# The prologue of a Mamba-and-FFN kernel on one core: cumulative sums on TensorE, scale tables loaded by blocks of 32 partitions, the time-step chain earlier

## The chip, the core and the metric

The kernel runs on one core of a Trainium2 chip. The metric is the device time of one execution in microseconds. TensorE multiplies matrices, VectorE, ScalarE and GpSimd work on tiles in SBUF and PSUM, and SyncE mostly issues transfers. Each engine runs its own instructions in the order in which they are written, and waits on semaphores for the others.

## The reference

```python
xn = _layernorm(x)                                   # x: 1024 x 512
out = x + mamba(xn) + ffn(xn)
# mamba: 128 heads of 64, 8 groups with a state of 128
gate, xBC, dt = split(xn @ in_proj_w.T)
xBC = silu(causal_conv4(xBC) + conv_b)               # x, B, C
dt  = softplus(dt + dt_bias);  Adt = -exp(A_log) * dt
A_cumsum = cumsum(Adt) within each chunk of the sequence
Y = (C B^T * exp(A_cumsum[i] - A_cumsum[j])) (x dt)  # inside a chunk
  + C state * exp(A_cumsum)                          # state: decayed sum over earlier chunks
y = rmsnorm_by_group((Y + D x) * silu(gate)) * norm_w;  mamba = y @ out_proj_w.T
# ffn: weights quantised in groups of 32 inputs and back again
q  = clip(round(w / scale + zp), 0, 15);  ffn = xn @ ((q - zp) * scale).T + bias
```

## The kernel before

The kernel works in chunks of 128 positions (8 chunks) and in pairs of heads (64 pairs, 8 for each group). Every product that needs the precision of float32 is made from three matmuls of high and low parts (`w_hi`, `w_lo`, `xn_hi`, `xn_lo`); ScalarE makes the high parts (`split_hi`) and GpSimd the low parts (`split_lo`).

A prologue comes first, and then a loop over 8 groups and 64 pairs, in which TensorE is hardly ever idle. The order is written out by hand for each engine; nothing schedules it. The prologue does the following.

- SyncE loads the scales, x, the weights of the time step (`DT0`) and of the first pair (`X0`) and small parameters, all on one queue. VectorE takes the reciprocal of the scales (L620), SyncE writes it to DRAM (L207), waits for it, and then loads for each quarter `kt` of the FFN the weights and three tables of 128 x 512: inverse scales, zero points, scales (`load_ffn`, L212 and L216). Each table is four rows, every row repeated for 32 partitions in one transfer. The B and C weights of group 0 stand in the queue behind the second quarter.
- VectorE makes the layernorm (L624 to L631). TensorE transposes it (L859) and projects dt, X, B and C in that order (`project`, L831).
- The time step: VectorE adds the bias and takes the absolute value (L652, L653), ScalarE makes `te` = exp(-|v|) (L451), its logarithm and a second exponential (L459, L461), and VectorE closes the softplus with three passes (L661 to L663), multiplies by A (L664) and runs eight scans of 128 columns (L667), the cumulative sums by chunk, heads on the partitions.
- From these sums ScalarE makes eight decays, one for each chunk (L478), the decay at the end of a chunk (L480) and exp of the sums (L482). Four tables are turned by TensorE, positions to the partitions (`turn_table`, L901 and L903), and VectorE copies each into `tt`, the vectors of all pairs (`keep`, L691). SyncE writes sums, exp of the sums and `tt` to DRAM, from where the loop reads them (L229, L239, L242).
- The FFN: GpSimd quantises (L317, L319), ScalarE rounds and clips by four passes (`round_ffn`, L420 to L426), GpSimd dequantises (L324, L326), ScalarE and GpSimd split the result (L430, L333). TensorE runs eight tiles of twelve matmuls (`ffn_tile`, L885), VectorE adds them to `acc` (L697). Behind the last of these additions the loop begins.

Of the kernel before, what the change touches and what calls it, by code (L numbers as in the profile page):

```python
# [5 lines left out]
P = 128  # L6
# [36 lines left out]
def mamba_ffn_kernel(nc, x, w_in, conv_par, dt_bias, a_log, d_pairs, norm_w, w_out, w_ffn, b_ffn, q_scale, q_zp, out):  # L43
    with ExitStack() as ctx:
# [3 lines left out]
        def sem(name):  # L48
# [15 lines left out]
        xT = [sb(f"xT{s}", [P, SEQ]) for s in range(2)]  # L64
        b_T = sb("b_T", [P, SEQ])
        c_T = sb("c_T", [P, SEQ])
        b_nat = sb("b_nat", [P, NCH, STATE])
        g_T = sb("g_T", [P, SEQ])
# [31 lines left out]
        ffn_st = [[ys[:, 4224 + (3 * s + j) * HID:4224 + (3 * s + j + 1) * HID] for j in range(3)] + [zs[:, s * HID:(s + 1) * HID]]  # L100
                  for s in range(2)]
        ffn_st.append([xT[1][:, 0:HID], xT[1][:, HID:], b_nat[:, 0:CPB, :].rearrange("p c n -> p (c n)"),
                       b_nat[:, CPB:, :].rearrange("p c n -> p (c n)")])
        ffn_st.append([g_T[:, 0:HID], g_T[:, HID:], st[:, 0:CPB, :].rearrange("p c n -> p (c n)"), c_T[:, HID:]])
# [36 lines left out]
        ffn_quant, ffn_round, ffn_deq = sem("ffn_quant"), sem("ffn_round"), sem("ffn_deq")  # L141
# [34 lines left out]
        def _(sp):  # L176
            sp.dma_start(inv_raw[:, :], q_scale.rearrange("g (a o) -> (g a) o", o=INV_W)).then_inc(scale_in, 16)
            x_tiles = x.rearrange("(i p) k -> p i k", p=P)
            for i in range(0, 8, 4):
                sp.dma_start(acc[:, i:i + 4, :], x_tiles[:, i:i + 4, :]).then_inc(x_in[i // 4], 16)  # L180
# [45 lines left out]
            sp.wait_ge(dt_step, 16)
# [816 lines left out]
```

## Time and profile before

| | us |
|---|---|
| median of 3 runs | 1687.32 (1686.87 to 1687.69) |
| the profiled execution | 1686.69 |
| its span, first to last instruction | 1684.9 |
| TensorE busy, share of the span | 1629.1, 97% |
| VectorE, ScalarE, GpSimd busy | 1259.8, 1018.0, 811.7 |

A busy share is a mean over the prologue and the loop, which have different limits. The span is cut at the last addition of the FFN to tell them apart.

### The profile page before, as it was taken

Reading aid. Unit: us, or ns where it says so; the run is one execution under the profiler, and the core shown is the slowest. Engines: PE = TensorE matmul, PEld = TensorE weight load, DVE = VectorE, ACT = ScalarE, POOL = GpSimd, SP = SyncE. Lnnn points to the kernel's source line nnn. Section 1 sums busy time; section 2 is a strip of 40 time slices with the busy share of each in tenths; the row PEclk is TensorE's granted clock in tenths of the full one; section 3 lists DMA queues with packets and bytes.
Section 4 is the critical chain, followed back from the end, with each engine's and each line's share of the span. In section 5 each row is a group of like instructions: output and inputs, shape, how many; then the busy total and the mean of one; then the engine's idle time right before and its main releaser. Section 6 shows DMA issues by size and latency. Waiting matters only on the chain.

```text
span 1684.9 us, 33695 instructions
## 1 busy us (share of the span) xinstructions
PE 1629.1 (97%) x9952; PEld 1382.8 (82%) x9952; DVE 1259.8 (75%) x2261; ACT 1018.0 (60%) x2002; POOL 811.7 (48%) x510
## 2 busy tenths in 40 slices
PE   3599999999999999999999999999999999999999
PEld 3488888888888888888888888888888888888887
DVE  4778875788748886588757887488865887578873
ACT  3537763677627774477636776277744776367751
POOL 2906662267605674066613675056730666136750
PEclk9699999999999999999999999999999999999999
DMA  5153432235213442034312342134420343123411
GB/s 162 31 144 105 125 88 48 57 103 123 60 37 95 111 110 65 18 106 121 88 47 62 98 132 58 31 98 108 115 59 22 105 121 86 47 62 98 132 42 50
DMA packets 96653, 141.98 MB, mean 84 GB/s; under 512 B 36096, under 2 KB 36096, under 8 KB 96512
## 3 DMA queue, kind: packets, MB, share of 16 engines
q1 hardware_dynamic: 96640, 141.82, 31.4%
q8 instruction: 6, 0.10, 0.0%
q14 instruction: 7, 0.06, 0.0%
HBM read 136.43 MB, written 5.34 MB: 84 GB/s over the span
## 4 chain that ended last, share of the span: by engine, by line
PE 92%; DVE 4%; SPq 1%; DMA 1%; ACT 1%; issue 1%; POOL 0%; DVEq 0%; ACTq 0%; POOLq 0%
PE ps L831 44%; PE ps L1004 21%; PE ps L971 7%; PE ps L960 6%; PE ps L947 6%; PE ps L935 4%; PE ps L885 1%; DVE y_lo L790 1%; PE ps L850 1%; DMA xT<-q_scale_dram 1%; PE ps L988 1%; DVE b_T L614 1%; SPq L216 1%; DVE em L667 1%; PE ps L841 0%
## 5 line engine op out<-in xcount | busy, mean ns | idle before, releaser
L307 POOL TENSOR_TENSOR w_lo<-w_raw,w_hi 128x512 fp32r<-128x512 f32 x150 | 196.4, 1312 | 689.5 <-ACT w_hi L401 668.3
L831 PE MATMUL ps<-xn_hi,w_hi 128*128 128x512 f32 x1184 | 482.2, 407 | 20.7 <-POOL w_lo L307 20.7
L831 PE MATMUL ps<-xn_hi,w_lo 128*128 128x512 f32 x1184 | 463.9, 392 | 0.0
L831 PE MATMUL ps<-xn_lo,w_hi 128*128 128x512 f32 x1184 | 462.5, 391 | 0.0
L513 ACT ACTIVATE ps<-rows,vec 128x128 f32<-128x128 f32 x1024 | 308.9, 353 | 76.7 <-DVE ys L778 45.4
L614 DVE SCALAR_TENSOR_TENSOR xT<-ps,cpar,xT 128x512 f32<-128x512 f32 (+3 forms) x390 | 291.3, 747 | 9.2
L831 PEld LDWEIGHTS ps<-xn_hi,w_hi 128*128 128x128 f32 x1184 | 223.7, 189 | 62.4 <-issue 22.8
L831 PEld LDWEIGHTS ps<-xn_hi,w_lo 128*128 128x128 f32 x1184 | 223.0, 188 | 49.4
L831 PEld LDWEIGHTS ps<-xn_lo,w_hi 128*128 128x128 f32 x1184 | 224.1, 189 | 40.3
L790 DVE TENSOR_TENSOR y_lo<-ys,y_hi 128x512 fp32r<-128x512 f32 x128 | 105.5, 829 | 167.0 <-ACT y_hi L553 167.0
L553 ACT ACTIVATE y_hi<-ys 128x512 fp32r<-128x512 f32 x128 | 78.9, 628 | 220.5 <-PE ps L1004 219.7
L1004 PE MATMUL ps<-wo_hi,y_hi 128*128 128x512 f32 x512 | 203.1, 397 | 5.4 <-DVE y_lo L790 5.4
L1004 PE MATMUL ps<-wo_hi,y_lo 128*128 128x512 f32 x512 | 199.6, 390 | 0.0
L1004 PE MATMUL ps<-wo_lo,y_hi 128*128 128x512 f32 x512 | 199.5, 390 | 0.0
L778 DVE SCALAR_TENSOR_TENSOR ys<-xT,vec,ps 128x1024 f32 x64 | 82.0, 1281 | 126.4 <-PE ps L971 126.4
L370 POOL TENSOR_TENSOR ys<-ys,yoff 128x896 f32 x64 | 136.4, 2131 | 69.5 <-DVE ys L778 69.5
L373 POOL TENSOR_TENSOR ys<-ys,zs 128x1024 f32 x64 | 154.4, 2412 | 17.1 <-POOL ys L370 17.1
L743 DVE SCALAR_TENSOR_TENSOR em<-ps,g_T 128x1024 f32<-128x1024 f32 x128 | 156.2, 1220 | 6.6 <-ACT ps L513 1.6
L383 POOL TENSOR_TENSOR sqs<-sqs,ysq 128x1024 f32<-128x1024 f32 x64 | 153.4, 2397 | 7.9 <-POOL ysq L379 5.4
L759 DVE SCALAR_TENSOR_TENSOR st<-st,vec,ps 128x64 f32<-128x64 f32 x768 | 152.9, 275 | 2.2
L401 ACT ACTIVATE w_hi<-w_raw 128x512 fp32r<-128x512 f32 x150 | 93.1, 626 | 79.1 <-DMA w_raw<-w_in_dram 79.1
L379 POOL TENSOR_TENSOR ysq<-ys 128x512 f32 x128 | 130.5, 1040 | 14.3 <-POOL ys L373 14.3
(144 smaller groups left out, 2389.7 us busy)
## 6 DMA issues: line engine op xcount, KB each, us to landing
w_raw<-w_in_dram SPq DMA_DIRECT2D x150, 256.0 KB, 3.4
yoff<-exp_cumsum SPq DMA_DIRECT2D x128, 224.0 KB, 3.6
rows<-cumsum_rows SPq DMA_DIRECT2D x64, 256.0 KB, 3.8
wo_raw<-w_out_dram SPq DMA_DIRECT2D x64, 256.0 KB, 2.6
rows<-cumsum_rows SPq DMA_DIRECT2D x64, 192.0 KB, 3.9
rows<-cumsum_rows SPq DMA_DIRECT2D x64, 128.0 KB, 3.9
rows<-cumsum_rows SPq DMA_DIRECT2D x64, 64.0 KB, 4.1
pair_vectors<-ys SPq DMA_DIRECT2D x1, 2112.0 KB, 7.7
```

Source lines behind the costliest of these rows:

```text
L307: eng.tensor_tensor(w_lo[slot][:, :], w_raw[slot][:, :], w_hi[slot][:, :].bitcast(F32), ALU.subtract).then_inc(lo_ready[slot], 1)
L370: eng.tensor_tensor(y_off, y_off, yoff[:, CH:], ALU.add).then_inc(y_summed, 1)
L373: eng.tensor_tensor(y, y, zs[:, :], ALU.mult).then_inc(y_gated, 1)
L379: ins = eng.tensor_tensor(ysq[:, half * HALF:(half + 1) * HALF], yh, yh, ALU.mult)
L383: eng.tensor_tensor(sqs[:, :], sqs[:, :], ysq[:, :], ALU.add).then_inc(sq_added, 1)
L513: ins = eng.activation(fy[:, cs].rearrange("p (b i) -> p b i", b=SUB), rows[:, :, h, c, :], ACT.Exp, bias=v[:, NEG_ACS + 2 * c + h:NEG_ACS ...
L614: eng.scalar_tensor_tensor(out=dst[:, lo:hi], in0=src[:, lo - k:hi - k], scalar=cp[:, TAPS - 1 - k:TAPS - k], in1=dst[:, lo:hi], op0=ALU.m ...
L743: eng.scalar_tensor_tensor(out=em[:, h, :], in0=fy, scalar=1.0, in1=g_T[:, :], op0=ALU.min, op1=ALU.mult).then_inc(m_ready, 1)
L759: eng.scalar_tensor_tensor(out=st[:, c, hs], in0=st[:, c - 1, hs], scalar=v[:, DEC + 2 * c + h:DEC + 2 * c + h + 1], in1=fn[:, c * CH + h ...
L790: eng.tensor_tensor(y_lo[half][:, :, :], src, y_hi[half][:, :, :].bitcast(F32), ALU.subtract).then_inc(y_lo_ready, 1)
L831: ins = eng.matmul(dst[:, h, :], w[slot][:, kt * P:(kt + 1) * P], a[:, kt, h * HALF:(h + 1) * HALF], start=(kt == 0 and n == 0), stop=(kt ...
L1004: ins = eng.matmul(ps_a[:, i % 2, :], a[half][:, k, :], w[:, ws], start=(n == 0), stop=(n == 23))
```

## The change

Nothing in the loop is changed but one wait of SyncE that always holds there. In the prologue:

- The weights `DT0` and `X0`, `dt_bias`, A (now as a row for all partitions, `a_row`) and the write of the inverse scales go to ScalarE's queue. x comes in eight transfers, each with a semaphore.
- The tables of all four quarters stand in one tile each (`ffn_inv`, `ffn_z`, `ffn_s`), loaded by four transfers: a block of 32 partitions, for each partition the four rows of the four quarters. To make room, `xT[1]` and `c_T` become one tile `xc`, and `b_nat` and `g_T` one tile `bg`.
- The cumulative sum is a product with a triangular matrix. TensorE transposes dt, VectorE multiplies by A, and TensorE makes the sums from `mask` in both layouts (`sum_rows`, and `sum_table(mask)`), the sums of what follows in a chunk from `after`, and the chunk's whole sum from `ones`. The scans, the decays by chunk and `turn_table` go.
- Rounding of two quarters goes to VectorE (`clip_ffn`). GpSimd quantises all quarters, then dequantises all. The splits of the B and C weights come ahead of the last two quarters.

```diff
+        xc = sb("xc", [P, 2, SEQ])
+        bg = sb("bg", [P, 2, SEQ])
...
+            for i in range(8):
+                sp.dma_start(acc[:, i, :], x_tiles[:, i, :]).then_inc(x_in[i], 16)
...
+            def load_scales(dst, src, landed):
+
+                by_block = src.rearrange("(k j) o -> j k o", k=KT)
+                for j in range(P // QUANT_GROUP):
+                    rows_j = slice(j * QUANT_GROUP, (j + 1) * QUANT_GROUP)
+                    sp.dma_start(dst[rows_j, :, :], by_block[j].unsqueeze(0).to_broadcast([QUANT_GROUP, KT, HID])).then_inc(landed, 16)
+
+            load_ffn(0)
+            sp.wait_ge(inv_out, 16)
+            load_scales(ffn_inv, inv_d, inv_in)
+            load_scales(ffn_z, q_zp, zp_in)
+            load_w(0, B0, 1)
+            load_w(1, C0, 1)
+            load_ffn(1)
+            load_scales(ffn_s, q_scale, scale_in)
+            load_ffn(2)
+            load_ffn(3)
...
-            sp.wait_ge(dt_act, 4 + NCH + 2)
+            sp.wait_ge(dt_act, 5)
             sp.dma_start(ecs_d, zs[:, :]).then_inc(scratch_out, 16)
 
-            sp.wait_ge(vec_kept, 6)
+            sp.wait_ge(dt_step, 12)
+            sp.wait_ge(vec_kept, 2)
+            sp.wait_ge(dt_act, 7)
             sp.dma_start(vec_d, tt).then_inc(scratch_out, 16)
...
             quantise(0)
             quantise(1)
+            split_lo(0, 1)
+            split_lo(1, 1)
             quantise(2)
+            quantise(3)
+            pool.wait_ge(ffn_quant, 8)
+            eng.memset(rows[:, :, :, :, :], FAR).then_inc(mask_step, 1)
             dequantise(0)
...
+            for slot, row in ((0, DT0), (1, X0)):
+                nc.scalar.dma_start(w_raw[slot][:, :], w_in[row * P:(row + 1) * P, :]).then_inc(raw_in[slot], 16)
...
+            eng.activation(tt.rearrange("p (q v) -> p q v", v=VEC)[:, :, DEC:DEC + 16].rearrange("p q (c h) -> p q c h", h=2),
+                           ft.rearrange("p (c q h) -> p q c h", c=NCH, h=2), ACT.Exp).then_inc(dt_act, 1)
...
+            def clip_ffn(kt):
+                w = ffn_w[kt]
+                dve.wait_ge(ffn_quant, kt * 2 + 2)
+                eng.tensor_scalar(w, w, ROUND, ROUND, ALU.add, ALU.max).then_inc(ffn_clip, 1)
+                dve.wait_ge(ffn_clip, (kt - 2) * 2 + 1)
+                eng.tensor_scalar(w, w, ROUND + QUANT_MAX, ROUND, ALU.min, ALU.subtract).then_inc(ffn_clip, 1)
...
-            step(eng.tensor_scalar(e0, dt, exp_a[:, 0:1], -1.0, ALU.mult, ALU.mult))
-            for c in range(NCH):
-                cs = slice(c * CH, (c + 1) * CH)
-                eng.tensor_tensor_scan(em[:, 1, cs], ones[:, :], em[:, 0, cs], 0.0, ALU.mult, ALU.add).then_inc(dt_step, 1)
...
+            def turn_dt():
+                pe.wait_ge(dt_step, 7)
...
+            def sum_rows():
+                pe.wait_ge(dt_step, 9)
+                pe.wait_ge(const_ready, 3)
+                for c in range(NCH):
+                    ins = eng.matmul(ft[:, c * CH:(c + 1) * CH], xw[:, c, :], mask[:, :], start=True, stop=True)
+                ins.then_inc(vec_turned, 1)
+
+            def sum_table(which):
+                for half in range(2):
+                    ins = eng.matmul(ps_t[:, half, :], which[:, :], xw[:, half * CPB:(half + 1) * CPB, :].rearrange("p c h -> p (c h)"),
+                                     start=True, stop=True)
+                ins.then_inc(vec_turned, 1)
+
+            pe.wait_ge(dt_step, 1)
+            project(ps_a, 1, 1, (0,))
+            turn_dt()
+            project(ps_a, 1, 1, (1,))
+            sum_rows()
             for i in range(8):
                 ffn_tile(i)
-                if i < 2:
-                    turn_table(2 + i)
+                if i == 0:
+                    pe.wait_ge(dt_step, 10)
+                    sum_table(mask)
+                if i == 1:
+                    pe.wait_ge(dt_step, 11)
+                    sum_table(after)
+                if i == 2:
+                    pe.wait_ge(dt_act, 6)
+                    sum_table(ones)
```

ScalarE, from the split of B's weights (`w_hi0`) to the first exponential of the time step (`xs`, which `te` lies in), before:

```order
L401 ACTIVATE w_hi0<-w_raw0 128x512 [waits lo_ready0,proj0,raw_in0]
L420 ACTIVATE ys<-ys 128x512 [waits ffn_quant]
L422 ACTIVATE ys<-ys,quant_bias 128x512 [waits ffn_round]
L424 ACTIVATE ys<-ys,quant_bias 128x512 [waits ffn_round]
L426 ACTIVATE ys<-ys 128x512 [waits ffn_round]
L430 ACTIVATE wo_hi<-ys 128x512 [waits ffn_deq]
L451 ACTIVATE xs<-em 128x1024 [waits dt_step]
L453 ACTIVATE exp_a<-dtb 128x1 [waits par_in]
```

The same stretch now:

```order
L410 ACTIVATE w_hi0<-w_raw0 128x512 [waits lo_ready0,proj0,raw_in0]
L410 ACTIVATE w_hi1<-w_raw1 128x512 [waits lo_ready1,proj1,raw_in1]
L462 ACTIVATE a_row<-a_row 128x128 [waits dt_in]
L435 ACTIVATE ys<-ys 128x512 [waits ffn_quant]
L437 ACTIVATE ys<-ys,quant_bias 128x512 [waits ffn_round]
L439 ACTIVATE ys<-ys,quant_bias 128x512 [waits ffn_round]
L441 ACTIVATE ys<-ys 128x512 [waits ffn_round]
...
L467 ACTIVATE xs<-em 128x1024 [waits dt_step]
```

The rows left out are a second rounding run. The high part of a quarter (L430), which waits for a dequantised quarter, no longer stands ahead of the exponential; the split of C's weights (`w_hi1`), which waits for the X projection (`proj1`), now does.

VectorE, from the closing passes of the softplus (`sqs` holds dt) to the first table of sums, before:

```order
L661 TENSOR_TENSOR xw<-xw,ysq 128x1024 [waits dt_act]
L662 TENSOR_TENSOR xw<-yoff,xw 128x1024 [waits dt_step]
L663 SCALAR_TENSOR_TENSOR sqs<-em,xw 128x1024 [waits dt_step]
L664 TENSOR_SCALAR em<-sqs,exp_a 128x1024 [waits dt_step]
L667 SCALAR_TENSOR_TENSOR em<-ones,em 128x128 [waits dt_step]
L667 SCALAR_TENSOR_TENSOR em<-ones,em 128x128 x7
L686 COPY ys<-dpar 128x64 [waits dt_step]
L687 COPY ys<-dpar 128x64
L614 SCALAR_TENSOR_TENSOR xT0<-ps,cpar0,xT0 128x512 [waits tap_first]
L614 SCALAR_TENSOR_TENSOR xT0<-ps,cpar0,xT0 128x512 [waits taps] x2
L691 TENSOR_SCALAR ys<-ps 128x64x16 [waits vec_turned]
```

The same stretch now:

```order
L674 TENSOR_SCALAR ys<-ys 128x512 [waits ffn_quant]
L676 TENSOR_SCALAR ys<-ys 128x512 [waits ffn_clip]
...
L682 TENSOR_TENSOR xw<-xw,zs 128x1024 [waits dt_act]
L683 TENSOR_TENSOR xw<-yoff,xw 128x1024 [waits dt_step]
L684 SCALAR_TENSOR_TENSOR sqs<-em,xw 128x1024 [waits dt_step]
L621 SCALAR_TENSOR_TENSOR xT0<-ps,cpar0,xT0 128x512 [waits tap_first,dt_step]
L621 SCALAR_TENSOR_TENSOR xT0<-ps,cpar0,xT0 128x512 [waits taps] x2
L694 SCALAR_TENSOR_TENSOR xw<-ps,a_row 128x1024 [waits vec_turned]
L696 TENSOR_SCALAR ys<-ps 128x64x16 [waits dt_step]
L697 MEMSET sqs 128x1024 [waits dt_step]
```

The eight scans are gone from behind the closing passes; four clipping passes (two are left out here) stand ahead of them, and the product with A comes behind TensorE's transposes.

## Rows read from the trace of the kernel before

**Rows 1.** The loop, busy us of each engine (count), granted clock, DMA share, GB/s

```profile
200.00:1600.00 1400.00, 1395.30 (x8627) 1186.29 (x8626) 1065.05 (x1946) 872.66 (x1737) 684.89 (x419) 1.00 0.31 83
```

**Rows 2.** TensorE in order of time: start us, duration us, [idle before <-releaser]

```profile
32.65 0.39 PE L831 MATMUL ps<-xn_hi,w_lo 128*128 128x512 f32 x1
...
50.08 0.77 PE L831 MATMUL ps<-xn_hi,w_hi 128*128 128x512 f32 x1 [17.04 <-POOL w_lo L307]
...
61.30 0.76 PE L831 MATMUL ps<-xn_hi,w_hi 128*128 128x512 f32 x1 [3.64 <-POOL w_lo L307]
...
74.87 1.97 PE L901 MATMUL ps<-ident,em 128*128 128x128 f32 x8 [6.45 <-DVE em L667]
79.54 1.94 PE L901 MATMUL ps<-ident,sqs 128*128 128x128 f32 x8 [2.70 <-DVE ys L691]
...
89.33 1.95 PE L903 MATMUL ps<-ident,dec_end 128*128 128x128 f32 x16
```

**Rows 3.** The chain that ended last, 0 to 130 us: start, duration, what

```profile
29.89 13.58 DMA xT<-q_scale_dram
...
63.97 10.85 DVE em L667 x8
...
91.28 11.17 PE ps L885 x48
```

**Rows 4.** Three stretches, columns as in rows 1; the last two are DMA share, GB/s

```profile
8.00:9.00 1.00, 0.00 (x0) 0.00 (x0) 1.00 (x3) 0.00 (x0) 0.00 (x0) 1.00 1.06 404
38.00:49.00 11.00, 0.00 (x0) 0.00 (x0) 0.00 (x0) 1.35 (x3) 5.30 (x5) 0.50 0.26 102
120.00:124.00 4.00, 3.68 (x24) 3.00 (x23) 3.96 (x11) 2.84 (x4) 1.28 (x1) 1.00 0.72 151
```

**Rows 5.** VectorE in order of time, columns as in rows 2

```profile
9.58 2.47 DVE L624 BATCH_NORM_STATS2 bn_raw<-acc 128x6 f32<-128x512 f32 x4 [0.32 <-DMA acc<-x_dram]
...
14.96 3.74 DVE L631 TENSOR_SCALAR ys<-acc,bn_out,rs 128x512 f32<-128x512 f32 x8
...
28.96 1.22 DVE L653 SCALAR_TENSOR_TENSOR em<-em 128x1024 f32<-128x1024 f32 x1
...
53.01 2.32 DVE L614 SCALAR_TENSOR_TENSOR xT<-ps,cpar,xT 128x511 f32<-128x511 f32 x3
...
57.87 2.17 DVE L662 TENSOR_TENSOR xw<-yoff,xw 128x1024 f32<-128x1024 f32 x1
60.07 2.17 DVE L663 SCALAR_TENSOR_TENSOR sqs<-em,xw 128x1024 f32<-128x1024 f32 x1
...
110.64 0.69 DVE L697 TENSOR_TENSOR acc<-ps,acc 128x512 f32<-128x512 f32 x1 [1.45 <-PE ps L885]
```

**Rows 6.** ScalarE in order of time, a rounding run and the logarithm

```profile
26.92 0.63 ACT L420 ACTIVATE ys<-ys 128x512 f32<-128x512 f32 x1 [3.93 <-POOL ys L319]
27.59 0.72 ACT L422 ACTIVATE ys<-ys,quant_bias 128x512 f32<-128x512 f32 x1
...
51.09 1.28 ACT L459 ACT_TABLE_LOAD   x1
52.38 1.06 ACT L459 ACTIVATE yoff<-xs 128x1024 f32<-128x1024 f32 x1
```

**Rows 7.** GpSimd, beside L662 and L663, and beside the scans

```profile
58.91 2.24 POOL L307 TENSOR_TENSOR w_lo<-w_raw,w_hi 128x512 fp32r<-128x512 f32 x1
...
67.91 1.27 POOL L326 TENSOR_TENSOR g_T<-g_T 128x512 f32<-128x512 f32 x1
```

**Rows 8.** SyncE's issues at the start of the loop: start us, time to issue

```profile
92.57 0.34 SPq L242 DMA_DIRECT2D pair_vectors<-ys  x1
101.03 0.96 SPq L187 DMA_DIRECT2D w_raw<-w_in_dram  x2
...
103.57 1.89 SPq L236 DMA_DIRECT2D rows<-cumsum_rows  x4
```

**Rows 9.** The page's transfers: KB each, us from issue to landing

```profile
rows<-cumsum_rows SPq DMA_DIRECT2D x64, 64.0 KB, 4.1
```

More of the change, by code:

```diff
@@ L63, in mamba_ffn_kernel @@
         acc = sb("acc", [P, SEQ // P, HID])
-        xT = [sb(f"xT{s}", [P, SEQ]) for s in range(2)]
+        xc = sb("xc", [P, 2, SEQ])
+        bg = sb("bg", [P, 2, SEQ])
+        xT = [sb("xT0", [P, SEQ])[:, :], xc[:, 0, :]]
         b_T = sb("b_T", [P, SEQ])
-        c_T = sb("c_T", [P, SEQ])
-        b_nat = sb("b_nat", [P, NCH, STATE])
-        g_T = sb("g_T", [P, SEQ])
+        c_T = xc[:, 1, :]
+        b_nat = bg[:, 0, :].rearrange("p (c n) -> p c n", c=NCH)
+        g_T = bg[:, 1, :]
         vec = [sb(f"vec{s}", [P, VEC]) for s in range(2)]
@@ L97, in mamba_ffn_kernel @@
         xn = ys[:, 0:8 * HID].rearrange("p (i k) -> p i k", i=8)
[L100 to L104, printed above, removed]
+        ffn_w = [ys[:, 4224 + kt * HID:4224 + (kt + 1) * HID] for kt in range(KT)]
+        ffn_z = bg[:, :, :].rearrange("p t (k o) -> p (t k) o", o=HID)
+        ffn_s = xc[:, :, :].rearrange("p t (k o) -> p (t k) o", o=HID)
+        ffn_inv = rows[:, :, :, :, :].rearrange("p b h c i -> p b (h c i)")
         ps = ctx.enter_context(nc.psum_tensor("ps", [P, 8, HALF], F32))
@@ L293, in _ @@
             eng.memset(quant_bias[:, 1:2], QUANT_MAX).then_inc(mask_step, 1)
[L294 removed]
+            eng.memset(after[:, :], 1.0).then_inc(mask_step, 1)
+            pool.wait_ge(mask_step, 6)
             eng.affine_select(out=ident[:, :], in_=ident[:, :], compare_op=ALU.not_equal, fill=1.0, base=0,
@@ L298, in _ @@
                               pattern=[[1, CH]], channel_multiplier=-1).then_inc(const_ready, 1)
-            eng.memset(rows[:, :, :, :, :], FAR).then_inc(mask_step, 1)
+            eng.affine_select(out=after[:, :], in_=after[:, :], compare_op=ALU.is_ge, fill=0.0, base=-1,
+                              pattern=[[-1, CH]], channel_multiplier=1).then_inc(const_ready, 1)
             def split_lo(slot, no, first=False):
@@ L665, in _, with by_pair, column @@
-            for c in range(NCH):
-                cs = slice(c * CH, (c + 1) * CH)
-                eng.tensor_tensor_scan(em[:, 1, cs], ones[:, :], em[:, 0, cs], 0.0, ALU.mult, ALU.add).then_inc(dt_step, 1)
-            dtn[0] += NCH
-            dve.wait_ge(dt_step, dtn[0])
+            taps_of(xT[0], fn, 1, cpar[0], 0)
+            def by_pair(table):
+                return table.rearrange("p (c q h) -> p q c h", c=NCH, h=2)
+            def column(kind):
+                return t3[:, :, kind:kind + 16].rearrange("p q (c h) -> p q c h", h=2)
@@ new lines, in _ @@
+            dve.wait_ge(vec_turned, 1)
+            step(eng.scalar_tensor_tensor(out=xw[:, :, :], in0=ft.rearrange("p (c h) -> p c h", c=NCH), scalar=-1.0,
+                                          in1=a_row[:, :].unsqueeze(1).to_broadcast([P, NCH, HEADS]), op0=ALU.mult, op1=ALU.mult))
+            step(eng.tensor_scalar(column(DT), by_pair(ft), 1.0, None, ALU.mult))
+            eng.memset(sqs[:, :], 0.0).then_inc(sqs_clear, 1)
+            taps_of(b_T, fy, 0, cpar[1], 1)
+            dve.wait_ge(vec_turned, 2)
@@ L671, in keep_b @@
+            step(eng.tensor_copy(e1, ft))
+            taps_of(b_T, fy, 1, cpar[1], 1)
+            dve.wait_ge(vec_turned, 3)
+            step(eng.tensor_scalar(column(NEG_ACS), by_pair(ft), -1.0, None, ALU.mult))
             def keep_b(n):
@@ L697, in add_ffn @@
                 eng.tensor_tensor(acc[:, i, :], ffn_ps(i), acc[:, i, :], ALU.add).then_inc(ffn_added, 1)
-            taps_of(xT[0], fn, 1, cpar[0], 0)
-            keep(NEG_ACS, -1.0)
-            dve.wait_ge(dt_act, 4 + NCH)
-            step(eng.tensor_tensor(tu, te, dt, ALU.mult))
-            keep(DT)
-            taps_of(b_T, fy, 0, cpar[1], 1)
-            keep(WD)
-            eng.memset(sqs[:, :], 0.0).then_inc(sqs_clear, 1)
-            taps_of(b_T, fy, 1, cpar[1], 1)
-            keep(DEC)
-            taps_of(c_T, fa, 0, cpar[0], 2)
+            taps_of(c_T, fa, 0, cpar_c, 2)
+            taps_of(c_T, fa, 1, cpar_c, 2)
             add_ffn(0)
-            taps_of(c_T, fa, 1, cpar[0], 2)
+            dve.wait_ge(dt_act, 6)
+            step(eng.tensor_tensor(column(WD), by_pair(te), column(DT), ALU.mult))
             for i in range(1, 8):
```

184 lines of the change are left out of this document (75 added, 109 removed).

## The prediction

> **What bounds the kernel now.** I looked first at where TensorE stands still, since it is 1395.3 us busy of the 1400 us between 200 and 1600 us [rows 1]: in the loop over pairs nothing but TensorE can give time, and no instruction of the loop is changed. All that the change can give lies ahead of the loop, which takes over behind the last addition of the FFN, at 110.64 + 0.69 = 111.3 us [rows 5]. TensorE's instructions in order of time show what is lost before: it stops at 33.0 us (32.65 + 0.39), waits 17.04, 3.64, 6.45 and 2.70 us, and pays for it with a low clock besides, eight transposes taking 1.97 and 1.94 us [rows 2]. The chain of waits names two owners [rows 3]: 13.58 us for the landing of a scale table and 10.85 us for eight scans on VectorE. Last the transfers: while the broadcast tables load, the 16 DMA engines are busy to 0.26 and move 102 GB/s; x came at 404 GB/s [rows 4]. A broadcast table of 256 KB thus takes 2.6 us, and twelve of them stand in one queue with the weights that TensorE waits for.
>
> **The change along its path.** I follow one chain from x to the first loop instruction and sum it up. The times are those of the profiled execution, 1686.69 us, 0.63 us under the median of 1687.32.
>
> *Loads and layernorm.* The weights of the time step and of the first pair (0.5 MB) now come over ScalarE's queue beside x instead of behind it. At 404 GB/s they push x's last tile from about 9.6 to 10.9 us. Eight waits by tile leave one of the statistics behind it (2.47 / 4 = 0.62) instead of four [rows 5]: layernorm ends at 11.5 instead of 12.05, and TensorE's X projection at 32.5 instead of 33.0. Bounds: 1.3 us earlier if the two queues don't hinder each other, 1 us later if x gets half of the engines for long.
>
> *Scale tables.* Twelve transfers of 256 KB as before, but each fills 32 partitions with four rows. The nearest row is the loop's load of `rows`, which has this very shape: 151 GB/s at a share of 0.72 [rows 4], so 1.7 us each. The eight of inverse scales and zero points then end near 10.9 + 13.6 = 24.5 us, the B and C weights behind them near 26, the scales and the last weights near 35. GpSimd wants B by about 30 and the last weights at 34.5 (below), so B has 4 us to spare and the last weights come just in time: these loads leave the path. The write of the inverse scales ahead of them is hidden by x, which fills the same queue until 10.9.
>
> *ScalarE.* The time-step chain doesn't start ahead of everything: in its queue the exponential `te` stands behind the split of C's weights, which must wait for the X projection (32.5), and behind two rounding runs. Split 0.63 and `a_row` 0.3 (my estimate, for an eighth of 1024 columns) give 33.5; two roundings of two passes at 0.63 and two at 0.72 with their gaps [rows 6] are 2.8 each: 39.1; `te` 1.06: 40.2.
>
> *VectorE.* Two steps at 1.22, three taps 2.32 [rows 5]: 45.0. Then four clipping passes that were ScalarE's. The nearest row is the normalising pass of the same size, 0.47 alone [rows 5]; under a busy GpSimd I take 0.75, so 3.0 together (bounds 1.9 and 6.9, the latter if each stands behind a GpSimd operation of 1.27 [rows 7]): 48.0. ScalarE has its logarithm and second exponential by then: two table loads and two passes (2.34 each) and two first taps (0.72, like a rounding pass) from 40.2 give 46.3. The three closing steps took 2.17 us, not 1.22, while GpSimd dequantised [rows 5], as it will again: 6.5, to 54.5 (bounds 3.7 and 7.4). The scans, 10.85 us, and the four ScalarE passes behind them are gone.
>
> *TensorE to the FFN.* It idles from about 40 on, so it starts at the low clock: eight transposes 1.94 [rows 2], to 56.4; the second half of C, 12 matmuls at 11.17 / 48 = 0.233 [rows 3], 2.8 and 1.0 more for the clock: 60.2. Behind it lie VectorE's taps, the product with A and the DT column (4.8). `sum_rows` is eight float32 products of 128 columns, the form of line 903: 1.95, to 62.2. The FFN also needs GpSimd: 34.5 (C's low part), sixteen operations at 1.3 and a memset of 1.8 give 57.1, and seven VectorE operations that stretch one from 1.27 to 2.24 [rows 7] some 4.5 more: 61.6. Two branches end within 0.6 us of each other.
>
> *FFN to the loop.* Eight tiles at 2.79 are 22.3. Three `sum_table` of 2 x 512 columns in float32 stand between them; no row shows that form. The columns are those of line 903 (8 x 128), so I take its 1.95, 5.85 in all; half of it, if it went like transposes, and its double at the low clock are the ends, of which I keep 2 us to either side, since the clock is up by then and the form is the same. `turn_b` 1.0, `scores_bc` 1.95, the last addition 0.69. 62.2 + 22.3 + 5.85 + 1.0 + 1.95 + 0.69 = 94.0.
>
> The loop starts 111.3 - 94.0 = 17.3 us earlier: 1686.69 - 17.3 = 1669.4, and **1670.0** beside the median. The new waits: TensorE waits for `te`'s steps with C's second half queued behind it, for which only c_T's taps wait; SyncE waits for three things ahead of the write of the pair vectors, with the whole loop's loads behind (a rival below).
>
> One rule speaks against the clipping on VectorE. The row shows a SBUF-only step at 2.17 beside GpSimd against 1.22 alone [rows 5]. The Trainium skill, SBUF — State Buffer, section "SBUF: two separate sides", has it that a VectorE operation with two SBUF inputs or in a two-port mode and a GpSimd operation that reads SBUF exclude each other for a whole instruction. By the rule each of the seven would stand behind 1.27 us, 6.9 + 7.4 instead of 3.0 + 6.5; by it the time would be 1674.8.
>
> **Rivals.** (1) *The block loads don't spread.* If they stay at 102 GB/s, 2.6 us each, the last tables and weights land at 10.9 + 12 x 2.6 + 3 = 45, GpSimd's 27.1 us run to 72, and the loop starts at 72 + 31.8 = 103.8: 1679.8. For it speaks that the shape is still a broadcast; against it the 151 GB/s of the loop's like loads. On the engines used, the Trainium skill (DMA: Bandwidth & Descriptors, "Why a DMA increments its semaphore by 16 and not by 1") takes the largest number up to 16 that divides the slowest dimension of both sides: 4 for the old loads, which the trace's 0.26 bears out, and 16 for 32 partitions, which only the loop's loads show here.
>
> (2) *VectorE and GpSimd block each other* through clipping and closing steps, up to 3.9 + 0.9 us more: 1674.8. For it the 2.17 of three rows in a row, against it that not every pass does it: a GpSimd operation beside the scans took 1.27 [rows 7].
>
> (3) *SyncE hands over late.* The pair vectors can be written once the `DEC` exponential is done, near 77.6; write and landing took 101.03 - 92.57 = 8.46, the `rows` loads are issued 2.54 to 4.0 later and land 4.1 after [rows 8, 9]: 94.1. ScalarE wants them at 94.0 and a table load of 1.28 and a little. So 1.4 us are free. Four more microseconds in that chain cost 2.6: 1672.6.
>
> (4) *Slower.* If a 32-partition block is served by fewer DMA engines than the old form, the loads hold everything: start = 10.9 + 12 p + 3.2 + 27.1 + 31.8 = 73 + 12 p, which passes 111.3 at p = 3.2 us for each load. With half of today's rate, p = 5.1, the loop starts at 134 and the time is 1710. The old form's four engines of sixteen show that a shape can do this; the loop's loads speak against it.
>
> (5) *Nothing comes of it*: p near 3.2, or several of the above together, 1687.
>
> **Numbers.** Forecast 0.61 with its own range 1665 to 1675; rival 1 0.08, 2 0.13, 3 0.10, 4 0.04, 5 0.04. Faster by more than 0.2% (3.4 us, about what a measurement can tell from no change): 0.61 + 0.08 + 0.13 + 0.10 = 0.92; within: 0.04; slower: 0.04. The range of 8 in 10 goes from 1662 (no contention at all, 3.9 us, and the sums cheap) to 1680 (rival 1).
>
> **What would show it.** Right: TensorE's first long wait behind the X projection is gone, it stops only between C's first half and the transposes of dt, near 40 to 54; the broadcast loads run above 150 GB/s; `te` near 39; the last FFN addition ends near 94; the loop's rows unchanged. Wrong: a wait of GpSimd for `xc` or `bg` beyond 30 us (rivals 1, 4); clipping passes above 1.2 us (2); ScalarE's first decays waiting for `rows` (3); or a loop that takes other than 1684.9 (the span) - 111.3 = 1573.6 us.

## The result, and the profile after

The changed kernel takes 1672.25 us (median of 4 runs, 1670.6 to 1672.47) against 1687.09 (4 runs, 1686.73 to 1687.69): a ratio of 0.9911, with a 95% interval of 0.9899 to 0.9923, 14.8 us faster. The forecast was 1670.0. The profiled run took 1672.45 us with a span of 1670.7; all times below are from one profile of each kernel, and line numbers are those of the kernel that the rows are from.

The loop is unchanged: the first row gives 1395.33 us of TensorE. Its columns are those of [rows 1]: the window, its length, the busy time of TensorE, of its weight loads, of VectorE, ScalarE and GpSimd, then the granted clock, the DMA share and GB/s. Below it, from the same view, are the stretch in which the tables land, at 241 GB/s and with all 16 DMA engines busy (1.06), where [rows 4] had 102 GB/s and a share of 0.26; and the stretch that is left to VectorE and GpSimd, 14.27 and 15.55 us busy in 16, TensorE 2.31.

```profile
200.00:1600.00 1400.00, 1395.33 (x8621) 1186.24 (x8620) 1063.46 (x1946) 872.90 (x1740) 683.83 (x418) 1.00 0.31 82
20.00:24.00 4.00, 4.00 (x26) 4.00 (x24) 3.33 (x5) 3.00 (x6) 1.05 (x1) 1.00 1.06 241
41.00:57.00 16.00, 2.31 (x11) 1.57 (x9) 14.27 (x12) 10.55 (x13) 15.55 (x11) 0.69 0.00 1
```

TensorE in order of time, columns as in [rows 2]. The waits of 17.04, 3.64, 6.45 and 2.70 us are gone; one of 15.31 us, for the time steps, stands in their place. The products that replace the scans are the rows of L915 and L920.

```profile
58.62 1.97 PE L908 MATMUL ps<-ident,sqs 128*128 128x128 f32 x8 [15.31 <-DVE sqs L684]
...
64.86 1.95 PE L915 MATMUL ps<-mask,xw 128*128 128x128 f32 x16
...
69.40 1.88 PE L920 MATMUL ps<-xw,mask 128*128 128x512 f32 x4
```

VectorE, columns as in [rows 5]: the end of layernorm's statistics, the normalising pass, the steps on `te`, the four clipping passes (L674, L676), the three closing steps, and the last addition of the FFN, whose row was 110.64 0.69.

```profile
9.70 4.09 DVE L631 BATCH_NORM_STATS2 bn_raw<-acc 128x6 f32<-128x512 f32 x6 [2.42 <-DMA acc<-x_dram]
...
16.06 3.74 DVE L638 TENSOR_SCALAR ys<-acc,bn_out,rs 128x512 f32<-128x512 f32 x8
...
42.45 0.69 DVE L668 TENSOR_SCALAR xw<-xs 128x1024 f32<-128x1024 f32 x1 [8.23 <-ACT xs L467]
...
46.67 1.07 DVE L674 TENSOR_SCALAR ys<-ys 128x512 f32<-128x512 f32 x1
47.78 1.38 DVE L676 TENSOR_SCALAR ys<-ys 128x512 f32<-128x512 f32 x1
49.08 1.48 DVE L674 TENSOR_SCALAR ys<-ys 128x512 f32<-128x512 f32 x1
50.59 1.37 DVE L676 TENSOR_SCALAR ys<-ys 128x512 f32<-128x512 f32 x1
51.88 2.28 DVE L682 TENSOR_TENSOR xw<-xw,zs 128x1024 f32<-128x1024 f32 x1
54.20 2.17 DVE L683 TENSOR_TENSOR xw<-yoff,xw 128x1024 f32<-128x1024 f32 x1
56.40 2.17 DVE L684 SCALAR_TENSOR_TENSOR sqs<-em,xw 128x1024 f32<-128x1024 f32 x1
...
96.64 0.69 DVE L722 TENSOR_TENSOR acc<-ps,acc 128x512 f32<-128x512 f32 x1 [1.45 <-PE ps L899]
```

The loop now starts at 96.64 + 0.69 = 97.3 us instead of 111.3, and the rest takes 1670.7 - 97.3 = 1573.4 us as before (1573.6). Of the 14.2 us between the two spans 14.0 are gained ahead of the loop. ScalarE's first table load of the loop waited for that addition, not for a transfer. The page's chain shows that a transfer was close behind: the last load of `rows`, which the first decays need, landed at 98.04, about 1 us before ScalarE could use it.

```profile
97.62 1.28 ACT L511 ACT_TABLE_LOAD   x1 [5.03 <-DVE acc L722]
```

```profile
93.13 4.91 DMA rows<-cumsum_rows
```

### The profile page after: what moved, and what is told of

It is laid out like the page before. It is cut to its first block, busy times and chain, and to the rows that moved or that the text cites. A ratio compares the mean times of both kernels' runs of the same rounds, so it can differ in the third digit from the quotient of the medians.

```text
span 1670.7 us, 33688 instructions
## 1 busy us (share of the span) xinstructions
PE 1628.3 (97%) x9948; PEld 1381.6 (83%) x9948; DVE 1250.4 (75%) x2256; ACT 1012.5 (61%) x1987; POOL 810.0 (48%) x512
## 4 chain that ended last, share of the span: by engine, by line
PE 93%; DVE 4%; DMA 1%; ACT 1%; issue 1%; SPq 0%; DVEq 0%; ACTq 0%
PE ps L848 45%; PE ps L1032 21%; PE ps L999 7%; PE ps L988 6%; PE ps L975 6%; PE ps L963 4%; DVE y_lo L807 1%; PE ps L867 1%; PE ps L1016 1%; DVE b_T L621 1%; PE ps L899 0%; DMA acc<-x_dram 0%; PE ps L858 0%; DMA pair_vectors<-ys 0%; ACT b_T L414 0%
## 5 line engine op out<-in xcount | busy, mean ns | idle before, releaser
L621 DVE SCALAR_TENSOR_TENSOR xc<-ps,cpar,xc 128x511 f32<-128x511 f32 (+2 forms) x240 | 179.3, 747 | 24.4 <-ACT xc L414 18.8
L760 DVE SCALAR_TENSOR_TENSOR em<-ps,bg 128x1024 f32<-128x1024 f32 x128 | 156.2, 1220 | 6.6 <-ACT ps L520 1.6
L621 DVE SCALAR_TENSOR_TENSOR xT<-ps,cpar,xT 128x511 f32<-128x511 f32 (+2 forms) x198 | 147.9, 747 | 4.7
```

What stands on the lines that cost most here:

```text
L621: eng.scalar_tensor_tensor(out=dst[:, lo:hi], in0=src[:, lo - k:hi - k], scalar=cp[:, TAPS - 1 - k:TAPS - k], in1=dst[:, lo:hi], op0=ALU.m ...
L760: eng.scalar_tensor_tensor(out=em[:, h, :], in0=fy, scalar=1.0, in1=g_T[:, :], op0=ALU.min, op1=ALU.mult).then_inc(m_ready, 1)
```

## The experiments

Ratios are to the kernel before, with 95% intervals in brackets.

**1. The changed kernel with the old loads.** The tables come in blocks of rows again, in the new places and order:

```
-                for j in range(P // QUANT_GROUP):
-                    rows_j = slice(j * QUANT_GROUP, (j + 1) * QUANT_GROUP)
-                    sp.dma_start(dst[rows_j, :, :], by_block[j].unsqueeze(0).to_broadcast([QUANT_GROUP, KT, HID])).then_inc(landed, 16)
+                for k in range(KT):
+                    groups = slice(k * (P // QUANT_GROUP), (k + 1) * (P // QUANT_GROUP))
+                    sp.dma_start(dst[:, k, :], src[groups, :].unsqueeze(1).to_broadcast([P // QUANT_GROUP, QUANT_GROUP, HID])).then_inc(landed, 16)
```

> The changed kernel with its twelve table loads in the old form (a quarter at a time, 128 partitions, four rows repeated), everything else as changed. Theory (the shape sets the rate): 2.6 us for each instead of 1.5, zero points landed near 33.8 instead of 24.2 us, the last weights near 47 instead of 32.7; GpSimd's low parts end near 71 instead of 63.4 and the FFN starts there instead of at 66.8: 4 us slower than the changed kernel, about 1676.5. By the prediction's rival 1 it would be 1679.8. Rival (the loads were off the path in any form, the gain came from the sums alone): as the changed kernel, 1672.

Measured 1683.71 us, ratio 0.9984 [0.9975, 0.9993]: 11.5 us worse than the changed kernel and nearly the time of before. The stretch of the first tables (columns as above), then VectorE and TensorE:

```profile
12.00:23.00 11.00, 5.88 (x33) 5.91 (x34) 9.68 (x30) 3.94 (x8) 0.00 (x0) 1.00 0.26 102
```

```profile
50.55 0.90 DVE L663 COPY ys<-dpar 128x64 f32<-128x64 f32 x1 [19.46 <-DMA dpar<-norm_w_dram]
```

```profile
69.96 1.97 PE L907 MATMUL ps<-ident,sqs 128*128 128x128 f32 x8 [18.50 <-DVE sqs L683]
```

Share and rate are those of before, 0.26 and 102 GB/s, so here the shape decides both. The Trainium skill (DMA: Bandwidth & Descriptors, "Why a DMA increments its semaphore by 16 and not by 1") takes as the number of engines the largest up to 16 that divides the slowest dimension of both sides; 0.26 of 16 engines against 1.06 in the stretch from 20 to 24 us agrees with 4 and 16. The rate grew by less than the share, 2.4 times against four; no run shows why. The loss is larger than the 4 us expected because of two waits that were in no sum. VectorE's copies of `dpar`, whose loads are among the last in SyncE's queue, wait 19.46 us and stand ahead of the steps on `te`; `te` was done at 43.2 and its first step began at 52.56, so they held it by 9.4 us. ScalarE's first tap waited for `cpar_c`, from the same end of the queue, until 49.95.

**2. The weights behind x.** The time step's and the first pair's weights go from ScalarE's queue to SyncE's, behind x:

```
-            for slot, row in ((0, DT0), (1, X0)):
-                nc.scalar.dma_start(w_raw[slot][:, :], w_in[row * P:(row + 1) * P, :]).then_inc(raw_in[slot], 16)
+            load_w(0, DT0)
+            load_w(1, X0)
```

> The changed kernel with the weights of the time step and of the first pair loaded by SyncE behind x; the small parameters stay on ScalarE's queue. Theory A (the 0.5 MB of weights hold x back): last tile of x near 11.7 instead of 13.07 us, the last statistic near 12.4 instead of 13.8, the loop and the end 1.4 us earlier, 1670.8. Theory B (the small transfers of the bias and of A's row, 128 pieces each, hold x back): unchanged, 13.07 and 1672.

Measured 1672.23 us, 0.9915 [0.9902, 0.9929]: no change, as theory B had it, but x did come earlier, as theory A had it. The statistics end 1.8 us earlier, at 11.98, but ScalarE has to split the weights ahead of layernorm's square root, and they land late:

```profile
13.35 0.63 ACT L412 ACTIVATE w_hi<-w_raw 128x512 fp32r<-128x512 f32 x1 [0.64 <-DMA w_raw<-w_in_dram]
14.00 1.28 ACT L450 ACT_TABLE_LOAD   x1
```

```profile
15.70 0.17 DVE L608 TENSOR_TENSOR rs<-rs 128x8 f32<-128x8 f32 x1 [2.60 <-ACT rs L453]
```

**3. The two small loads behind x.** `dt_bias` and `a_log` go to SyncE's queue, behind x; the weights stay:

```
-            nc.scalar.dma_start(dtb[:, :], dt_bias).then_inc(dt_in, 16)
-            nc.scalar.dma_start(a_row[:, :], a_log.rearrange("h o -> o h").to_broadcast([P, HEADS])).then_inc(dt_in, 16)
+            sp.dma_start(dtb[:, :], dt_bias).then_inc(dt_in, 16)
+            sp.dma_start(a_row[:, :], a_log.rearrange("h o -> o h").to_broadcast([P, HEADS])).then_inc(dt_in, 16)
```

> The changed kernel with the bias of the time step and A's row loaded by SyncE behind x; the weights stay on ScalarE's queue beside x. Theory B (the small transfers hold x back): the dip to 169 GB/s between 6 and 8 us goes, last tile near 11.3, last statistic near 12.2 instead of 13.8, the end 1.6 us earlier, 1670.6. Theory A (the weights do): unchanged, 13.07 and 1672.

Measured 1669.35 us, 0.99 [0.9885, 0.9915], 2.9 us under the changed kernel; the two intervals overlap, so the traces have to carry it. The same stretch of the changed kernel and of this one:

```profile
6.00:8.00 2.00, 0.00 (x0) 0.00 (x0) 0.69 (x1) 1.97 (x4) 1.05 (x1) 1.00 0.61 169
```

```profile
6.00:8.00 2.00, 0.00 (x0) 0.00 (x0) 1.48 (x3) 1.97 (x4) 1.69 (x2) 1.00 0.98 363
```

```profile
7.84 3.49 DVE L631 BATCH_NORM_STATS2 bn_raw<-acc 128x6 f32<-128x512 f32 x5 [0.30 <-DMA acc<-x_dram]
```

With the small loads beside x and the weights the rate falls to 169 GB/s in the middle of x; without them it doesn't. The last statistic ends at 11.3 instead of 13.8 us. Landing scatters by about 1 us between kernels that are alike up to there, but the profiles don't mix: 13.8, 12.8, 13.8 and 13.6 with the loads beside x (the changed kernel, experiments 1, 7 and 8), 11.3, 11.9, 11.9 and 11.5 with them behind it (this one, 9, 10 and 11). Experiment 2, where the small loads stay beside x and the weights go, has the dip too, earlier, and yet its last statistic ends at 11.98:

```profile
4.00:6.00 2.00, 0.00 (x0) 0.00 (x0) 0.69 (x1) 0.94 (x1) 0.00 (x0) 1.00 0.57 163
```

So taking away either of the two ends the statistics about 2 us earlier; it is late when both come beside it. How the small loads hold the stream is not shown: SyncE's eight issues of x took 5.83 us in the changed kernel against 3.96 here and 3.87 in experiment 2, and no run separates a slow issue from a slow transfer.

**4. x in two transfers of 1 MB** instead of eight of 256 KB, the statistics waiting for halves:

```
-            for i in range(8):
-                sp.dma_start(acc[:, i, :], x_tiles[:, i, :]).then_inc(x_in[i], 16)
+            for i in range(0, 8, 4):
+                sp.dma_start(acc[:, i:i + 4, :], x_tiles[:, i:i + 4, :]).then_inc(x_in[i // 4], 16)
```

> The changed kernel with x in two transfers of four tiles as before the change. Theory C (eight issues, 5.8 us on SyncE, hold x back): last tile near 11.5, statistics end near 13.0 instead of 13.8, the end about 0.8 us earlier. Theories A and B: x lands as late as now, 13, and four statistics stand behind it instead of one: they end near 15.7 and the end comes 1.9 us later, 1674.

Measured 1672.67 us, 0.9919 [0.9906, 0.9933]: the same. The second half lands at about 12.1, between theory C (11.5) and the others (13), and four statistics then stand behind it, to 14.6. That is 0.9 us earlier than the last tile of the changed kernel (13.07), no more than landing scatters, so this run neither clears nor convicts the eight issues. The statistics end 0.8 us later and the time doesn't: the transposes behind layernorm take 5.20 us instead of 6.12, and the projections start at 24.1 us against 24.0.

```profile
12.13 2.47 DVE L631 BATCH_NORM_STATS2 bn_raw<-acc 128x6 f32<-128x512 f32 x4 [0.98 <-DMA acc<-x_dram]
```

**5. The kernel before without its scans.** One multiplication stands for the product and the eight scans, so the cumulative sums are left out:

```
-            step(eng.tensor_scalar(e0, dt, exp_a[:, 0:1], -1.0, ALU.mult, ALU.mult))
-            for c in range(NCH):
-                cs = slice(c * CH, (c + 1) * CH)
-                eng.tensor_tensor_scan(em[:, 1, cs], ones[:, :], em[:, 0, cs], 0.0, ALU.mult, ALU.add).then_inc(dt_step, 1)
+            eng.tensor_scalar(e1, dt, exp_a[:, 0:1], -1.0, ALU.mult, ALU.mult).then_inc(dt_step, 1 + NCH)
+            dtn[0] += 1
```

> The kernel before, without its eight scans: the product of dt and A is written where the sums stood, so the cumulative sums are left out and everything computed from them is of other numbers; all later instructions stay. It prices the scans alone. Theory (they hold TensorE, and GpSimd's low parts, done at 71.9 us, are next): the turns start near 68.4 instead of 74.9, the FFN near 72 instead of 81.5 and with the clock up, the loop near 100.5: 1676. Rival (the scans were covered by GpSimd or by the loads): 1684 or more.

Measured 1677.02 us, 0.9939 [0.9926, 0.9953]: 9.9 us, nearly the 10.85 of the scans [rows 3]. The loop starts at 102.1; the theory had 100.5 and 1676.

**6. The kernel before with the block loads only**, in the new buffers and order, scans and rounding as they were:

```
+                by_block = src.rearrange("(k j) o -> j k o", k=KT)
+                for j in range(P // QUANT_GROUP):
+                    rows_j = slice(j * QUANT_GROUP, (j + 1) * QUANT_GROUP)
+                    sp.dma_start(dst[rows_j, :, :], by_block[j].unsqueeze(0).to_broadcast([QUANT_GROUP, KT, HID])).then_inc(landed, 16)
```

> The kernel before with nothing but its twelve table loads in the new form (blocks of 32 partitions into one tile for each kind of table, B and C weights behind the zero points); scans, time-step chain and all other orders as before. It prices the loads alone. Theory: zero points near 25 us, B's low part near 39.9 instead of 49.9, te near 39 instead of 49.3, the scans end near 65 instead of 74.8, the loop starts near 101.6: 1677.5. Rival (GpSimd's chain holds it all the same): less than 3 us of gain, 1684 or more.

Measured 1673.97 us, 0.992 [0.9907, 0.9934]: 12.9 us, 3.5 more than expected, from the block loads with their order in the queue and with GpSimd's fill of `rows`, which had to move behind its low parts since the inverse scales now lie there. This kernel is only 1.7 us behind the changed one. Parts that give 9.9 and 12.9 alone, and the moves of order besides, give 14.8 together. TensorE's first wait is halved, 17.04 to 8.34, and the scans are shorter, 1.1 us each on average instead of 1.36:

```profile
42.11 0.77 PE L840 MATMUL ps<-xn_hi,w_hi 128*128 128x512 f32 x1 [8.34 <-POOL w_lo L311]
```

```profile
55.60 8.80 DVE L676 TENSOR_TENSOR_SCAN em<-ones,em 128x128 f32<-128x128 f32 x8
```

The average hides two lengths. The view of one line gives the shortest, the median and the longest scan in ns, first here and then in the kernel before; below them is GpSimd's fill of `rows` in this kernel:

```profile
L676 DVE TENSOR_TENSOR_SCAN em<-ones,em x8: 393/1420/1444, 55.6 to 64.0; 128x128 f32<-128x128 f32 x8
L667 DVE TENSOR_TENSOR_SCAN em<-ones,em x8: 1398/1418/1451, 64.0 to 73.4; 128x128 f32<-128x128 f32 x8
63.43 1.80 POOL L357 MEMSET rows<- 128x2048 f32 x1
```

The last two scans, begun at 63.69 and 64.01 when GpSimd was at its fill, took 0.39 us; the six before them, and all eight in the kernel before, ran beside GpSimd's two-input operations and took 1.39 to 1.45. So a scan by itself is 0.39 us, eight are about 3.1 (an estimate, 8 x 0.39), and most of the 10.85 us of [rows 3] was waiting for GpSimd. Keeping the scans and moving GpSimd's work away from them was not tried.

**7. The clips behind the closing steps** on VectorE:

```
             taps_of(xT[0], fn, 0, cpar[0], 0)
-            clip_ffn(2)
-            clip_ffn(3)
...
             step(eng.scalar_tensor_tensor(out=dt, in0=e0, scalar=0.0, in1=tu, op0=ALU.max, op1=ALU.add))
+            clip_ffn(2)
+            clip_ffn(3)
```

> The changed kernel with the four clipping passes behind the three closing steps of the softplus instead of ahead of them. Theory (clips and closing steps are stretched by GpSimd's dequantising and lie on the path): the closing steps start near 48.5 instead of 51.9 and two of them run at 1.2 instead of 2.2 us since GpSimd then waits for the clips; dt is turned near 53.3 instead of 58.6; the clips take 0.5 to 0.7 each; GpSimd's low parts end near 64.5 and hold the FFN there: 2.3 us less, 1670. Rival (the passes are slow of themselves): closing steps 2.2 and clips 1.3 wherever they stand, dt turned near 55.5, low parts near 67, no gain or a loss of 1 us.

Measured 1670.75 us, 0.9905 [0.989, 0.9921]. VectorE, and what TensorE then waits for:

```profile
52.26 0.43 DVE L674 TENSOR_SCALAR ys<-ys 128x512 f32<-128x512 f32 x1
52.72 0.43 DVE L676 TENSOR_SCALAR ys<-ys 128x512 f32<-128x512 f32 x1
53.06 0.42 DVE L674 TENSOR_SCALAR ys<-ys 128x512 f32<-128x512 f32 x1
53.52 1.38 DVE L676 TENSOR_SCALAR ys<-ys 128x512 f32<-128x512 f32 x1
```

```profile
63.60 0.50 PE L899 MATMUL ps<-wo_hi,xn_hi 128*128 128x512 f32 x1 [1.98 <-POOL wo_lo L342]
```

While GpSimd stands waiting for the clips a pass takes 0.43 us; the fourth, begun as GpSimd works again, takes 1.38. So the passes are short and GpSimd makes them long. The transposes of the time steps start 6.3 us earlier (52.28; `te` was 1.0 earlier already, 40.37), but GpSimd, which had to wait, now ends last ahead of the FFN, and 2.9 us are left of it at the loop's start (94.4), 1.5 in the medians.

**8. The second exponential ahead of the rounding** on ScalarE:

```
-            round_ffn(0)
-            round_ffn(1)
-
             act.wait_ge(dt_step, 2)
...
             eng.activation(zs[:, :], yoff[:, :], ACT.Exp, scale=-1.0).then_inc(dt_act, 1)
+            round_ffn(0)
+            round_ffn(1)
```

> The changed kernel with ScalarE's two rounding runs behind the second exponential of the time-step chain instead of ahead of its first. Theory (the runs hold the chain by 5.4 us, and GpSimd's chain is close behind): te starts near 36 instead of 41.4, dt is turned near 49 instead of 58.6, GpSimd's low parts end near 62 and hold the FFN: 4.8 us less, 1667.5. Rival (the first rounding run gates GpSimd, so the low parts end later than now, above 66.8): no gain.

Measured 1669.04 us, 0.9895 [0.988, 0.991]: 3.2 us under the changed kernel. `te` moves from 41.38 to 34.96, the transposes only from 58.62 to 53.28, where the theory had 49, for the clips and closing steps still take 5.2 and 6.7 us; and the FFN starts at 63.30 behind a wait of 1.80 for GpSimd's `wo_lo`.

**9 to 11. What bounds it then.** The ninth makes edits 3 and 8 together. The tenth moves GpSimd's fill of `rows` behind its low parts besides. The eleventh keeps the small loads behind x and sets the whole chain of the time steps first on each engine:

```
 ScalarE   te, logarithm, second exponential; then the split of C's weights, both first taps, round_ffn(0), round_ffn(1)
 VectorE   the three closing steps; then the copies of dpar, taps_of(xT[0], fn, 0, cpar[0], 0), clip_ffn(2), clip_ffn(3)
 GpSimd    quantise 0 to 3, the split of C; dequantise 0, 1; ffn_low 0, 1; dequantise 2, 3; ffn_low 2, 3; the fill of rows
```

> Two edits that were timed alone are made together: the two small loads behind the tiles of x, and the rounding of blocks 0 and 1 behind the second exponential on ScalarE. Theory: each took its time from the same chain, but GpSimd is the next bound. In the kernel with the small loads moved GpSimd ends its quantising at 39.7 us and needs 2.3 us to fill rows, some 13 for the dequantising and 5 for the low parts, so the FFN's products start at about 60.5 where TensorE could start at about 58.6; the loop starts at about 91 and the time is about 1666.7 us, some 2.5 below either edit alone. Rival: the two edits add up, 2.9 + 3.2 us below the changed kernel, about 1666.1, with TensorE and not GpSimd ending last before the FFN. Second rival: the clips still hold the closing steps until GpSimd has quantised, so the second edit gives nothing more and the time stays at 1669.

> The kernel with both edits, and GpSimd's fill of rows (2.3 us) moved behind its low parts. Theory that GpSimd bounds the FFN's start there: the start comes earlier by up to 2.3 us, until TensorE's own order (turned time steps, half of C, row sums) ends last at about 58.6; the time is about 1665 us, 1.5 to 2 below the kernel with both edits. Rival: GpSimd waits instead for ScalarE's rounding, which comes later behind the second exponential, and the fill had stood in that wait: no difference.

> The whole chain of the time steps goes ahead of the FFN weights: ScalarE does its three functions before it splits C's weights, takes the first taps and rounds; VectorE does its closing steps before the copies of dpar, the taps and the clips; GpSimd splits C's weights behind the quantising, takes the low parts of blocks 0 and 1 before it dequantises 2 and 3, and fills rows last. Theory: the second exponential ends at 35.5 us, the closing steps at about 42, the turned time steps follow at 43 behind half of C; the FFN's start is then set by GpSimd alone, quantising to 36, eight steps of dequantising and low parts to about 56; the loop starts at about 86 and the time is about 1661 us. Rival: the clips and first taps now stand behind the closing steps, run beside GpSimd at 1.4 to 2.2 us each and end at about 50, so GpSimd dequantises 2 and 3 only at 52 to 54 and the FFN starts at about 60: 1665 us, no better than the fill moved. Second rival: with GpSimd no longer first, the loop waits for the pair vectors and rows that SyncE loads, which follow the sum tables: a wait of ScalarE for vec or rows at the loop's start, 1664 us or more.

Measured 1669.4 us (0.9894 [0.9877, 0.991]), 1668.67 us (0.9895 [0.9878, 0.9911]) and 1664.64 us (0.987 [0.9854, 0.9887]). TensorE's start of the FFN in the ninth and the tenth, and what GpSimd waits for in the tenth:

```profile
62.42 0.80 PE L899 MATMUL ps<-wo_hi,xn_hi 128*128 128x512 f32 x1 [3.02 <-POOL wo_lo L344]
```

```profile
61.01 0.80 PE L899 MATMUL ps<-wo_hi,xn_hi 128*128 128x512 f32 x1 [4.52 <-POOL wo_lo L344]
```

```profile
43.15 1.90 POOL L334 TENSOR_TENSOR ys<-ys,bg 128x512 f32<-128x512 f32 x1 [1.91 <-ACT ys L441]
```

The ninth is no faster than the eighth: its layernorm is earlier, but GpSimd ends last, as the theory had it, and 2 us later than I had counted. After waits of 3.02 and 4.52 us TensorE's clock was down besides: over the FFN's first products of the ninth (first row) the granted clock is 0.56, most of the time the 1.2 GHz level, and in the eighth, after a wait of 1.80 us, it is 1.00, the 2.4 GHz level (second row). From the FFN's start to the loop it takes 32.2 us in the ninth and 32.1 in the tenth against 30.8 in the seventh and eighth.

```profile
62.40:66.00 3.60, 3.58 (x9) 2.89 (x10) 1.44 (x2) 0.21 (x1) 3.60 (x3) 0.56 1.02 182
63.30:66.90 3.60, 3.60 (x14) 2.74 (x15) 1.74 (x3) 0.55 (x1) 3.60 (x3) 1.00 0.92 149
```

In the tenth the fill had stood in GpSimd's wait for ScalarE's rounding, 1.91 us, as the rival had it, and the times tell no difference. The eleventh is the fastest, 7.6 us under the changed kernel, its interval clear of that kernel's. There VectorE's product with A waits behind taps and clips, and TensorE's row sums behind it:

```profile
52.27 1.21 DVE L695 SCALAR_TENSOR_TENSOR xw<-ps,a_row 128x1024 f32<-128x1024 f32 x1
```

```profile
54.80 3.70 PE L916 MATMUL ps<-mask,xw 128*128 128x128 f32 x16 [8.56 <-DVE ys L697]
```

The stretch's row (PE busy, granted clock, DMA share, GB/s):

```profile
54.00:58.50 4.50, 3.70 (x17) 0.52 0.01 2
```

The sums take 3.70 us at a granted clock of 0.52, which is the 1.2 GHz level, after TensorE had stood 8.56 us; in the changed kernel they took 1.95. So the FFN starts at 58.2 where GpSimd, done at 57.6, would have let it; the theory had 56, the first rival 60. The first rival came closest, with its 1665 us and its clips beside GpSimd, 1.37 to 1.48 us each for the last three and done at 50.1. What was left there was not tried.

## Why the prediction came out 2.3 us low, step by step

The forecast had the loop start at 94.0 us; it starts at 97.3. The profiled run is 3.05 us above the forecast for it (1672.45 against 1669.4), the median 2.3 above 1670.0. Along the path the delay is 2.7 us at the end of the X projection, 2.3 at `te`, 4.1 at the end of the closing steps, 4.6 at the end of the row sums and 3.3 at the loop. That the time fell well inside the range is in part luck, as later steps were cheaper than their terms.

*Loads and layernorm: failed.* "Layernorm ends at 11.5", at worst 1 us later: the last statistic ended at 13.8. I had counted the weights that share the engines with x, at x's own rate, but not the two small loads, of 128 rows each, which I took for nothing. Experiment 3 shows them worth some 2 us beside the weights, experiment 2 that the weights delay x too, with no gain from moving them. The X projection ended 2.7 us late, at 35.2 instead of 32.5; 2.3 of that are the statistics.

*Scale tables: off the path as forecast, with a wrong rate.* All twelve and the last weights were to be there near 35; GpSimd's work on the last two weight blocks began at 37.25 without waiting for a transfer. The tables ran at 241 GB/s and not at the 151 taken from the loop's row, which made up for x's late end: the zero points were there at 24.3, where 24.5 was forecast. Rival 1 had the direction and too small a price, 1679.8 against 1683.71 in experiment 1, since the waits for `dpar` and `cpar_c` were not in its sum.

*ScalarE: right in order,* its split of C and two roundings ahead of `te`, which starts at 41.38 for 39.1, less late than the X projection ahead of it.

*VectorE: the clips were mis-sized.* 3.0 us forecast, 5.2 measured (46.67 to 51.88); three of the four lie above the 1.2 us that the prediction gave as the sign of rival 2. Closing steps 6.5 forecast, 6.6 measured. So rival 2 had the mechanism, and of its 4.8 us about 2.3 came. The rule of the Trainium skill on SBUF — State Buffer ("SBUF: two separate sides") had priced the two at 6.9 and 7.4. Its mechanism agrees: an operation beside GpSimd is longer by about 0.95 us whatever its own length, 0.43 to 1.38 for a clip and 1.22 to 2.17 for a closing step (the first clip by 0.64); experiment 7 shows 0.43 without that. Its size was under the rule's bound, as the wait is for the rest of a GpSimd operation, not for all of it: each clip above ends 0.28 us behind the GpSimd operation beside which it began, each closing step 1.07 to 1.09. GpSimd beside the second and third clip:

```profile
47.42 1.45 POOL L332 TENSOR_TENSOR ys<-ys,bg 128x512 f32<-128x512 f32 x1
48.95 1.32 POOL L335 TENSOR_TENSOR ys<-ys,xc 128x512 f32<-128x512 f32 x1
```

I had multiplied the clips, 0.47 to 0.75, where a fixed time is added; that is the error. What was said against rival 2 was a misreading: beside the scans the GpSimd operation kept its 1.27 us [rows 7], but the scans were the ones that waited, 1.42 us for 0.39 (experiment 6).

*TensorE to the FFN: right in form, late mostly by what stood ahead* (sum rows to 66.8 instead of 62.2; 4.1 of the 4.6 us were there when VectorE's closing steps ended). The second half of C took 4.43 us by the chain where 3.8 were forecast. The two branches didn't end together: GpSimd's low parts ended at 63.4, so it was VectorE that bounded, and GpSimd came next as soon as VectorE was relieved (experiments 7 to 10). GpSimd's own sum was loose: seven stretches from 1.27 to 2.24 are 6.8 us and not 4.5, and in the changed kernel only three of its two-input operations took over 2.1 us.

*FFN to the loop: right in form, 1.3 us too dear.* 30.5 us against 31.8, which hides part of what was late before; the sum tables took 1.88 against 1.95, and 1.72 or 1.73 of each by the chain. Rival 3, a late handover by SyncE, didn't come about: the loop's start waited for the last addition (5.03 us of idle ScalarE ended by it, and 4.99 in the eleventh experiment, whose loop starts 8.3 us earlier). Its margin was small, about 1 us where 1.4 were forecast, and in experiment 1 the first decays did wait 0.16 us for `rows`.

## What to carry to other kernels

Look at which dimension of a transfer stands outermost: a broadcast table laid out so that 32 partitions come first moved here at 241 instead of 102 GB/s. Price a VectorE pass that reads only SBUF, beside two-input operations of GpSimd, by a fixed addition for each instruction (0.95 us here), not by a factor: short passes suffer most. The taps, which read PSUM too, kept their 0.75 us beside GpSimd. Before replacing a slow pass, see how long it is by itself: the scans were 0.39 us each by themselves and 1.36 beside GpSimd. Before adding two gains, ask which wait ends last once the first is made; here 9.9 and 12.9 alone gave 14.8 together, and the order of work on three engines at once, with the small loads moved, gave 7.6 more where the best single moves gave 2.9 and 3.2.

## What the runs showed of the hardware that I had not expected

Two small loads (128 rows of 4 and of 512 bytes) on a second queue, with 0.5 MB of weights on it, came with a fall of a stream of 256 KB tiles from 363 to 169 GB/s for about 2 us, and with an end about as much later; without the weights the dip stayed (163 GB/s) and the late end didn't. A scan over 128 columns took 0.39 us beside GpSimd's fill and about 1.42 beside its two-input operations, with the same operands.
